# Token lists built by groups of four experts, with the first gathers beside the later groups

### What is the reference?

```python
def reference(x, ...):                       # x: (2, 2048, 128), float32
    xn = layernorm(x)
    # recurrent block on xn: H = 16 heads of dk = 8
    h = rms_norm(xn, ln1_w);  xx = shift(h) - h
    r, k, v, g, w = projections of h + xx * mu_{r,k,v,g,w}
    decay = exp(-exp(w0 + tanh(xw @ wA) @ wB))
    # per token: o = r . (S + u * k v^T);  S = decay * S + k v^T
    o = groupnorm(o) * silu(xg @ Wg)
    s = xn + o @ Wo
    s = s + gelu(rms_norm(s, ln2_w) @ ffn_w1) @ ffn_w2
    # expert block on the same xn: E = 16 experts, FF = 512, each takes its best tokens
    scores = sigmoid(xn @ gate_w.T)          # (4096, 16)
    topk_score, topk_ids = top_k(scores.T, cap)   # cap = 512 tokens for each expert
    xin = xn[topk_ids]
    eo = silu(xin @ gw + gb) * (xin @ up_w + up_b)
    eo = (eo @ down_w + down_b) * topk_score
    m = zeros.at[topk_ids].add(eo) + shared_expert(xn)
    return x + s * silu(m)
```

### What does the change do?

The one-hots and the list matmuls go by groups of four experts over all tokens, not by quarters of the tokens over all experts. After the first group its lists are spread and turned into indices (`list_out(0, 1)`, `idx_out(0, 1)`), the other three groups follow together. GpSimd starts its gathers after the first indices. The slots are split by three arithmetic operations where there were five with integers between. The buffers of expert 0 lie outside the first one-hots, so its first weights are loaded earlier; `selscore` is computed after the slots; the wait for the stored bias sums moves from the head of VectorE's loop to the first two `scale_y`. VectorE's first loop steps go back to the order of the others, without the scans ahead. TensorE's calls around the lists are put in another order, and the spread lists use one bank (`pR[1]`).

```diff
@@ -36,6 +36,7 @@
 NT = TOK // P
 ROW = D + E
 SHIGH, SLOW = 32, 16
+ROUNDER = 1.5 * 2.0 ** 23 * SLOW
 LOW = 14
 ROUNDS = 15
 HIGH_ROUNDS = 8
@@ -154,19 +155,23 @@
         rs = sb("rs", [P, NRS, SEG])
         k_sb, v_sb, ruk, og = (sb(n, [P, SEG])[:, :] for n in ("k_sb", "v_sb", "ruk", "og"))
         r_sb, g_sb, dec, cv = ([sb(f"{n}{i}", [P, SEG])[:, :] for i in range(2)] for n in ("r", "g", "dec", "cv"))
-        x2 = sb("x2", [P, NB, P])
-        h2T = sb("h2T", [P, SEG])
+        x2_h2T = sb("x2_h2T", [P, 2 * SEG])
+        x2 = x2_h2T[:, 0:SEG].rearrange("p (b c) -> p b c", b=NB)
+        h2T = x2_h2T[:, SEG:2 * SEG]
         gl = sb("gl", [P, NF, SEG])
         h2 = gl[:, NF - 1, :].rearrange("p (b c) -> p b c", b=NB)
+        score = sb("score", [P, SEG])[:, :]
         QC = P
         carve, restart = region("second", 9280)
         shs = carve(2, SEG)
         shu = carve(2, SEG)
         down_b = carve(NSEG, P)
         one_a = [carve(SHIGH * QC // 2).bitcast(F16).rearrange("p (g s e) -> p g s e", s=SHIGH, e=4) for _ in range(2)]
-        one_b = [carve(SLOW * QC // 2).bitcast(F16).rearrange("p (g s e) -> p g s e", s=SLOW, e=4) for _ in range(2)]
+        one_b = [ap.bitcast(F16).rearrange("p (g s e) -> p g s e", s=SLOW, e=4)
+                 for ap in (carve(SLOW * QC // 2), x2_h2T[:, :])]
+        w_gu = [carve(2, FF)]
         list_ab = carve(E // 4, SLOW)
         stats = shu[:, :, :].rearrange("p a b -> p (a b)")[:, 0:NT * 6].rearrange("p (i c) -> p i c", c=6)
         gate_pad = one_a[0].rearrange("p g s e -> p (g s e)").bitcast(F32)[:, 0:NSEG * P].rearrange(
@@ -174,21 +179,21 @@
         restart()
         hid = carve(NF, SEG)
         sg = carve(2, SEG)
-        wx = carve(2 * 3, FF).rearrange("p (s k) f -> p s k f", s=2)
+        w_gu.append(carve(2, FF))
+        w_dn = [carve(FF) for _ in range(2)]
         xg_second = carve(2 * NB, ROW).rearrange("p (s b) c -> p s b c", s=2)
-        xinT = carve(2, SEG)
+        xinT = [score, carve(SEG)]
         y = sb("y", [P, 2, NB, P])
         selscore = sb("selscore", [P, SEG])
-        score = sb("score", [P, SEG])[:, :]
         tmp = sb("tmp", [P, 4, SEG])
         gt, eq, eqc, junk = (tmp[:, i, :] for i in range(4))
         sel, posc = eqc, junk
-        xg_tmp = tmp[:, :, :].rearrange("p a b -> p (a b)")[:, 0:2 * NB * ROW].rearrange(
+        xg_tmp = tmp[:, :, :].rearrange("p a b -> p (a b)")[:, 4 * SEG - 2 * NB * ROW:4 * SEG].rearrange(
             "p (s b c) -> p s b c", s=2, b=NB)
-        xg = [xg_second[:, 0], xg_second[:, 1], xg_tmp[:, 0], xg_tmp[:, 1]]
+        xg = [xg_tmp[:, 0], xg_tmp[:, 1], xg_second[:, 0], xg_second[:, 1]]
         ones1 = sb("ones1", [P, 1])
         ones_row = ones1[:, 0:1].to_broadcast([P, SEG])
-        slot_i = tmp[:, 1:4, :].bitcast(I32)
+        slot_t = tmp[:, 1, :]
         slot_f = gt.bitcast(F16)
         pG = [ps(f"pG{i}", [P, SEG]) for i in range(2)]
...
@@ -410,14 +414,15 @@
                 for q in range(NSEG):
                     sp.dma_start(rv[q], xa[:, NB * q:NB * q + NB, :]).then_inc(table_written, 16)
                 spread_v(1)
+                load_gu(0)
                 for c in range(NSEG):
                     sp.wait_ge(pY_taken, EARLY + c + 1)
                     sp.dma_start(moe_sum[c * SEG:(c + 1) * SEG, :].rearrange("(b p) c -> p b c", p=P),
                                  y[:, c % 2, :, :]).then_inc(sum_set[c % 2], 16)
-                sp.wait_ge(list_ready, 1)
-                for e in range(2):
-                    load_gu(e)
-                    load_dn(e)
+                sp.wait_ge(list_ready, E // 4)
+                load_dn(0)
+                load_gu(1)
+                load_dn(1)
                 sp.wait_ge(table_written, TABLE)
                 for p in range(1, NSEG + 1):
                     e0 = 2 * (p - 1)
@@ -540,13 +545,14 @@
                     shared_prod(n, 1)
                     for i in {4: (0,), 5: (1,), 6: (2,)}.get(n, ()):
                         kv(1, i)
+                pool.wait_ge(table_written, TABLE)
                 pool.wait_ge(idx_ready, 1)
-                pool.wait_ge(table_written, TABLE)
                 gather(0, 0, 1, 2, 3)
                 kv(1, 3)
+                gather(1, 0, 1, 2, 3)
                 kv(1, 4)
-                gather(1, 0, 1, 2, 3)
                 kv(1, 5)
+                diff(3)
                 kv(1, 6)
                 kv(1, 7)
                 for t in sum_set:
@@ -554,7 +560,7 @@
                 for p in range(1, NSEG):
                     c, e0 = p + 1, 2 * (p - 1)
-                    if p + 2 < NSEG:
+                    if 1 < p < NSEG - 2:
                         diff(p + 2)
                     gather(e0 + 2, 0, 1, 2, 3)
                     if p >= 2:
@@ -709,7 +715,6 @@
                     link.step(V.tensor_tensor(sel, eqc, gt, ALU.add))
                     link.step(V.tensor_tensor_scan(posc, ones_row, sel, 0.0, ALU.mult, ALU.add))
                     V.tensor_copy(cnt[:, 2:3], posc[:, SEG - 1:SEG]).then_inc(count_ready, 1)
-                    V.tensor_tensor(selscore[:, :], sel, score, ALU.mult).then_inc(selscore_ready, 1)
                     link.step(V.scalar_tensor_tensor(eq, sel, -float(TOK), posc, ALU.mult, ALU.add))
                 def place():
@@ -717,6 +722,7 @@
                     v.wait_ge(total_ready, ROUNDS + 2)
                     link.step(V.tensor_scalar(lim[:, 0:1], pU[1][:, 4:5], TOK - 1.0, None, ALU.add))
                     V.tensor_scalar(gt, eq, lim[:, 0:1], None, ALU.add).then_inc(slot_ready, 1)
+                    V.tensor_tensor(selscore[:, :], sel, score, ALU.mult).then_inc(selscore_ready, 1)
                 def rows_of_scores():
@@ -729,52 +735,53 @@
                 def turn():
                     v.wait_ge(slotT_ready, 1)
-                    V.tensor_copy(slot_i[:, 0, :], pR[0][:, :]).then_inc(slotT_used, 1)
+                    link.step(V.tensor_scalar(slot_t, pR[0][:, :], 0.5 - 0.5 * SLOW, ROUNDER, ALU.add, ALU.add))
+                    link.step(V.tensor_scalar(slot_f[:, 0:NB * P], slot_t, -ROUNDER, 1.0 / SLOW, ALU.add, ALU.mult))
+                    V.scalar_tensor_tensor(slot_f[:, NB * P:2 * NB * P], slot_f[:, 0:NB * P], -float(SLOW), pR[0][:, :],
+                                           ALU.mult, ALU.add).then_inc(slotT_used, 1)
                     v.wait_ge(slotT_used, 1)
-                    link.sig(V.tensor_scalar(slot_i[:, 1, :], slot_i[:, 0, :], 4, None, ALU.logical_shift_right))
-                    link.step(V.tensor_scalar(slot_i[:, 2, :], slot_i[:, 0, :], SLOW - 1, None, ALU.bitwise_and))
-                    link.sig(V.tensor_copy(slot_f[:, 0:NB * P], slot_i[:, 1, :]))
-                    link.step(V.tensor_copy(slot_f[:, NB * P:2 * NB * P], slot_i[:, 2, :]))
-                def onehots(q):
-                    after(v, onehot_used, q - 1)
-                    t = slice(q * QC, (q + 1) * QC)
-                    a, b = one_a[q % 2], one_b[q % 2]
+                def onehots(g, between=None):
+                    after(v, list_ready, g - 1)
+                    a, b = one_a[g % 2], one_b[g % 2]
                     def spread(row, values):
-                        return row.rearrange("p (g e) -> p g e", e=4).unsqueeze(2).to_broadcast(
+                        return row.rearrange("p (t g e) -> p t g e", g=E // 4, e=4)[:, :, g, :].unsqueeze(2).to_broadcast(
                             [P, QC // 4, values, 4])
                     def ramp(values):
                         return iota[:, 0:4 * values].rearrange("p (s e) -> p s e", e=4).unsqueeze(1).to_broadcast(
                             [P, QC // 4, values, 4])
-                    link.sig(V.tensor_tensor(b, spread(slot_f[:, NB * P:2 * NB * P][:, t], SLOW), ramp(SLOW),
-                                             ALU.is_equal))
-                    V.tensor_tensor(a, spread(slot_f[:, t], SHIGH), ramp(SHIGH), ALU.is_equal)
+                    link.sig(V.tensor_tensor(b, spread(slot_f[:, NB * P:2 * NB * P], SLOW), ramp(SLOW), ALU.is_equal))
+                    if between:
+                        between()
+                    V.tensor_tensor(a, spread(slot_f[:, 0:NB * P], SHIGH), ramp(SHIGH), ALU.is_equal)
                     v.wait_ge(linked, link.n)
-                    V.tensor_tensor(b, b, spread(tokval[:, t], SLOW), ALU.mult).then_inc(onehot_ready, 1)
-                def list_out():
-                    v.wait_ge(list_ready, 1)
+                    V.tensor_tensor(b, b, spread(tokval[:, :], SLOW), ALU.mult).then_inc(onehot_ready, 1)
+                def list_out(lo, hi):
+                    v.wait_ge(list_ready, hi)
                     both = pU[1][:, 0:256].rearrange("p (g b f) -> p g f b", g=4, f=4)
-                    link.step(V.tensor_scalar(list_ab, both[:, :, 0, :], own4[:, 0:1], None, ALU.mult))
+                    part = list_ab[:, lo:hi]
+                    link.step(V.tensor_scalar(part, both[:, lo:hi, 0, :], own4[:, 0:1], None, ALU.mult))
```

(122 more changed lines are left out.)

### What did one profiled run look like?

How to read it: one execution, slowest core, us unless ns; L and a number is a source line. 1 busy time by engine, 2 the same in 40 slices (tenths; PEclk the granted TensorE clock), 3 DMA queues, 4 the chain that set the end, 5 groups by cost and what they waited for, 6 DMA issues and landing times.

```text
span 525.2 us, 6252 instructions
## 1 busy us (share of the span) xinstructions
PE 439.3 (84%) x2068; PEld 254.8 (49%) x2068; DVE 389.2 (74%) x750; ACT 274.4 (52%) x452; POOL 281.5 (54%) x205
## 2 busy tenths in 40 slices
PE   0847677776685699999999999999999999999850
PEld 0524244342485254565375375455556556656630
DVE  7675487587983969879969978987986985834317
ACT  3568584473111526564753845756486385356333
POOL 3972194146107836385655837638556576624540
PEclk9979879799899789999999999999999999999985
DMA  8301947000125573294357439329438533333249
GB/s 222 96 0 36 237 109 160 1 1 0 41 67 168 140 178 42 81 200 114 74 134 190 72 91 223 50 74 198 116 72 182 147 79 58 91 66 57 33 72 269
DMA packets 46784, 55.70 MB, mean 106 GB/s; under 512 B 4832, under 2 KB 39072, under 8 KB 45728
## 3 DMA queue, kind: packets, MB, share of 16 engines
q1 hardware_dynamic: 35488, 46.38, 33.7%
q0 software_dynamic: 11264, 8.92, 11.4%
HBM read 42.44 MB, written 12.85 MB: 105 GB/s over the span
## 4 chain that ended last, share of the span: by engine, by line
PE 56%; DVE 25%; ACT 8%; issue 5%; DMA 3%; POOL 1%; POOLq 0%; DVEq 0%; SPq 0%; ACTq 0%
PE pY L1443 8%; PE pG L1431 7%; PE pU L1432 6%; PE pR L1247 5%; DVE state L589 5%; PE pR L1315 5%; PE pR L1307 4%; DVE rs L598 3%; ACT tmp L1117 3%; PE pO L1273 3%; DVE mix L581 2%; PE pG L1326 2%; PE pU L1327 2%; PE pY L1478 2%; DVE state L614 2%
## 5 line engine op out<-in xcount | busy, mean ns | idle before, releaser
L485 POOL DMA_INDIRECT moe_sum<-y,idx x64 | 115.3, 1802 | 96.6 <-DVE y L791 80.0
L589 DVE TENSOR_TENSOR_SCAN state<-dec,state 128x512 f32<-128x512 f32 x64 | 94.1, 1470 | 9.9 <-issue 8.7
L1099 ACT ACTIVATE second<-pG,ex_bias 128x512 f32<-128x512 f32 x64 | 44.1, 690 | 69.7 <-PE pU L1432 69.5
L784 DVE SCALAR_TENSOR_TENSOR second<-pU,ex_bias,second 128x512 f32<-128x512 f32 x64 | 47.3, 740 | 35.0 <-PE pY L1443 25.2
L1431 PE MATMUL pG<-second 128*128 128x512 f32 x128 | 69.4, 625 | 4.2 <-DVE second L784 4.1
L1432 PE MATMUL pU<-second 128*128 128x512 f32 x128 | 66.3, 599 | 0.0
L1443 PEld LDWEIGHTS pY<-second 128*128 128x128 f32 x496 | 57.5, 192 | 12.6 <-issue 7.4
L1443 PE MATMUL pY<-second 128*128 128x128 f32 x496 | 58.5, 276 | 3.2 <-issue 1.6
L473 POOL DMA_INDIRECT second<-row_table,idx x32 | 36.3, 1136 | 32.5 <-DVE idx L775 23.4
L598 DVE TENSOR_TENSOR rs<-r,state 128x512 f32<-128x512 f32 x64 | 45.3, 707 | 5.5 <-PE pO L1273 4.9
L473 POOL DMA_INDIRECT tmp<-row_table,idx x32 | 37.4, 1170 | 9.3 <-issue 9.0
(11 more groups left out here) (196 smaller groups left out, 788.6 us busy)
## 6 DMA issues: line engine op xcount, KB each, us to landing
state<-v_dram SPq DMA_DIRECT2D x8, 2048.0 KB, 12.8
second<-in_ex_gu SPq DMA_DIRECT2D x16, 512.0 KB, 3.8
second<-in_ex_dn SPq DMA_DIRECT2D x16, 256.0 KB, 2.6
row_table<-xa SPq DMA_DIRECT2D x8, 288.0 KB, 9.2
state<-in_x SPq DMA_DIRECT2D x4, 512.0 KB, 5.8
v_dram<-v_sb SPq DMA_DIRECT2D x8, 256.0 KB
moe_sum<-y SPq DMA_DIRECT2D x8, 256.0 KB, 2.3
xa<-in_x SPq DMA_DIRECT2D x8, 256.0 KB, 13.8
```

Of the source, the lines that this page charges most:

```text
L485: G.indirect_dma_start(moe_sum[:, :], bass.IndirectOffsetOnAxis(ap=idx[:, e * NB + q:e * NB + q + 1], axis=0), y[:, e % 2, q, :], None, co ...
L589: V.tensor_tensor_scan(kvS[:, i, 1:SEG + 1], dec[c % 2], kvS[:, i, 1:SEG + 1], kvS[:, i, 0:1], ALU.mult, ALU.add).then_inc(scan_done, 1)
L784: V.scalar_tensor_tensor(hid[:, f, :], pU[f % 2][:, :], ex_bias[:, 1, e * NF + f:e * NF + f + 1], sg[:, f % 2, :], ALU.add, ALU.mult).then ...
L1099: A.activation(sg[:, f % 2, :], pG[f % 2][:, :], ACT.Silu, bias=ex_bias[:, 0, e * NF + f:e * NF + f + 1]).then_inc(sg_ready, 1)
```

### What were the times without the change?

| | |
|---|---|
| time, median of 3 runs | 526.23 us (526.21 to 526.49) |
| profiled execution, its own time | 527.0 us |
| its span in the profile | 525.2 us |
| mean granted TensorE clock | 0.943 |
| PE (TensorE matmul) busy | 439.3 us, 84% |
| DVE (VectorE) busy | 389.2 us, 74% |
| ACT (ScalarE) busy | 274.4 us, 52% |
| POOL (GpSimd) busy | 281.5 us, 54% |
| chain of waits, by engine | PE 56%, DVE 25%, ACT 8%, issue 5%, DMA 3% |

### What happened to the run time?

Run time went down by 1.3%.

The changed kernel takes 519.52 us, median of five runs (514.68 to 521.84), against 526.49 (526.21 to 528.06) for the kernel before it, run in the same rounds. The ratio is 0.9871, with a 95% interval of 0.984 to 0.9903: about 6.8 us faster.

The account below looks back on a forecast made before the run. The prediction took TensorE to end last before the loop and to bound the loop itself. Centring 2.7, first-product wait 4.1 and half-speed matmuls 1.4 summed to about 8 us less: 518.0 us, range 513.5 to 522.5.

Parts of the forecast that it names:

- the centring comes 2.5 to 3 us earlier: Start of main loop: TensorE loses about 3 us of idle time around the old lists; 2.5 to 3 us gained.
- the first product of an expert follows two scans instead of four: First loop step on VectorE: fewer scans ahead of the product, so TensorE's 4.09 us wait should go; the larger term.
- the 1 to 2 us of half-speed matmuls: TensorE behind the wait for an expert's first product: slow-clock matmuls go with that wait, 1 to 2 us.
- gathers leave the path: Before the main loop: group 0 has its indices near 147 us, so gathers no longer delay; no gain of its own.
- the forecast's way to the other side: List building and first stage: GpSimd beside one-hots stretches both, last list later, TensorE waits; about 529 us, slower chance 0.05.
- TensorE carries the gain to the end: Main loop: TensorE, busy 210.56 of 215 us against VectorE's 182.81, should keep the gain despite the moved scans.

### Why the time was right, and one of its reasons was not

**The time.** Forecast were 518.0 us with a range of 513.5 to 522.5, and about 8 us less; measured were 519.52 (0.9871 of the kernel before, 0.984 to 0.9903), about 6.8 us less. Counted in the profiles from the last threshold of the expert search, which stands ahead of all changed computing, the gain is 8.0 us (403.5 to the end, against 411.5).

**The main cause.** The change lets the rows of the first experts be gathered while VectorE still builds the other lists. Held back until all indices are there, the same kernel took 527.72 us, 1.0008 of the kernel before (0.9972 to 1.0045): without the early gathers all is lost. Two things hang on them. The rows are there when TensorE comes to turn them (with late gathers it waited 8.20 us there). And GpSimd's program around the start of the loop, eight gathers, five products and a difference, starts at 142.43 us instead of 159.46 and ends near 164.8, before the third scan, the one that it used to stall, and early enough for the difference that the first product of an expert waits for.

Which of the two weighs more depends on the lists. With lists by groups and late gathers it is the rows: with the gathers held and the products and the difference put early, the second wait was gone and the kernel still took 527.27 us. Against lists by quarters, whose last indices come 5 us sooner, it is GpSimd's program. The kernel before with all the new orders, but lists by quarters and late gathers, reached TensorE's centring matmul as early as the changed kernel (53.66 and 53.27 us behind the last threshold of the search). VectorE then waited 11.93 us for the difference, and expert 0's down matmuls came 5.6 us later than in the changed kernel.

**The forecast that the centring comes 2.5 to 3 us earlier, from less idle time of TensorE around the lists.** It comes 2.85 us earlier, counted from that threshold, 53.27 against 56.12. The size was right. How it comes about was told in part only. TensorE's idle time from the threshold up to that matmul fell by 2.1 us, from 16.9 to 14.8. It was VectorE that came last there (TensorE waited 4.01 us for it), but VectorE had itself waited 3.36 us for TensorE's last list matmuls. The one-hots start 5.2 us earlier (17.8 against 23.0 us after the threshold), with the sums, offsets and transposes ahead of the shared expert's matmuls, 1.9 us of slot operations for 3.4, and two mixes of the recurrence (2.46 us) no longer ahead of them; part of that is given back where GpSimd's products run beside them, as the first group took 6.85 us where a quarter had taken 4.48. And the first scan no longer waits for the stored bias sums. The new orders and this moved wait are enough for the gain: with them, but lists by quarters and late gathers, the matmul stood at 53.66 us, and with the loop order alone at 56.50.

**The forecast that the first product of an expert follows two scans instead of four, one of them of 5.73 us, and so TensorE's 4.09 us wait goes.** The wait went (the matmul starts without a gap), and the 1 to 2 us of half-speed matmuls behind it too: the two pairs behind the gap took 2.08 and 1.91 us and take 1.02 each. But the reason failed. With the four scans put back ahead of the product the changed kernel took 517.61 us (0.9852 of the kernel before, 0.9771 to 0.9933), no slower, and 403.2 us from the threshold to the end against 403.5. TensorE then waited 1.85 us for the product, and without these scans ahead it waits 1.22 and 0.40 us a little further on, so expert 0's down matmuls start as early in both. The 5.73 us scan had been read as part of VectorE's order; it was a scan of 1.27 us that stood while GpSimd ran three products and a difference, 172.47 to 177.17 us in the profile before:

```profile
172.47 3.70 POOL L461 TENSOR_TENSOR state<-state,k_sb 128x512 f32<-128x512 f32 x3
176.14 1.03 POOL L453 TENSOR_TENSOR xx<-hT 128x512 f32<-128x512 f32 x1
```

With these products moved to an earlier place in the kernel before, all four scans took 1.27 to 1.29 us and the wait was 0.48 us, though the time stayed at 526.53 us, since the lists came later. Both cures work, and they do not add: in the kernel before, with GpSimd late, the loop order and an earlier difference took the wait from 4.09 to 0.33 us and the time to 0.9882 (0.9812 to 0.9952).

On such stalls the Trainium skill, SBUF — State Buffer, "Who interferes with whom", says that a VectorE instruction with two inputs in SBUF contends with a GpSimd instruction that reads SBUF, as a lock and not as shared bandwidth. By that the scan and the products would not run side by side, and the trace agrees: 4.7 us of GpSimd's work and 1.27 us of scan make 5.97 us, near the 5.73 us seen.

**The forecast that gathers leave the path.** They did, and this was treated as a remark beside the sum where it was its condition: the list of all groups comes 5 us later than the quarters' did (last indices 50.4 us after the threshold against 45.2). The one-hots end at the same time in both (41.1 and 41.0 us), but TensorE, with bias sums ahead of the last group in its order, starts that group's list matmuls 4.6 us behind them and not 0.9. With the gathers waiting for it, the change would be worth nothing. So the forecast's way to the other side, that both engines stretch and the last list comes later, did come in part (the stretched first group, the later last list), but the loss followed only where the gathers waited for that list.

**The forecast that TensorE carries the gain to the end.** It did, all but about 1 us: counted from the threshold, expert 0's down matmuls start 9.0 us earlier, expert 1's 7.8, and the kernel ends 8.0 earlier, with TensorE busy 210.96 of 215 us in between.

**What stays open.** With all the new orders but lists by quarters and late gathers the kernel before took 519.89 us (0.9863, 0.9798 to 0.9928). The times do not tell it from the changed kernel, while the profiles, one of each, say that the changed kernel is 5.6 us ahead from the threshold to the end. That kernel also lacks the shorter slot operations and the early load of the first weights (TensorE waited 0.45 us for those); they were not tested alone. Nor was the earlier difference tested apart from the loop order.

### What carries over to other kernels?

When a VectorE instruction takes several times the duration of its like, read GpSimd's timeline beside it before its place in the program is blamed: moving the GpSimd work helps only if it lands beside nothing that is on the path (five products moved to an idle stretch of GpSimd made the lists later by about as much as they freed, 526.53 us against 526.8). Start what a slow queue must do as soon as its first inputs exist, even if the whole then ends later. And where the first stage drifts between runs, compare stages from the last operation ahead of what was changed.

### What did the runs show of the hardware that was not expected?

The first stage, up to the last threshold of the search, took two lengths, though its computing is the same in all kernels (the traces have 252 matmul instructions in it in each of the eight). The last threshold stood at 109.40 to 109.70 us in four profiles and at 113.11 to 114.65 in the other four, and the times lie in two bands 4 to 5 us apart whatever the kernel (the kernel before: mostly 526 to 527.5, now and then 522.4 to 523.1). The granted clock goes with it: between 75 and 109 us it was 0.90 in the four profiles with the early threshold and 0.82 to 0.88 in the other four. The rows (window, length, busy time of PE, PEld, DVE, ACT and POOL, clock, DMA share and GB/s) are of the kernel before, of the changed one, and of the changed one with its gathers held, whose program is the same up to there:

```profile
75.00:109.00 34.00, 26.47 (x98) 14.50 (x96) 23.73 (x55) 17.73 (x42) 13.99 (x11) 0.84 0.28 62
```

```profile
75.00:109.00 34.00, 25.99 (x102) 13.48 (x100) 27.63 (x62) 18.06 (x45) 15.02 (x10) 0.90 0.34 78
```

```profile
75.00:109.00 34.00, 27.37 (x98) 14.96 (x97) 23.44 (x56) 17.69 (x41) 13.79 (x11) 0.82 0.34 78
```

In the search TensorE works between waits, and these mean clocks lie between its two levels, 1.2 and 2.4 GHz: part of the stretch was granted at either. That the clock is the cause of the two bands was not tested. The Trainium skill, TensorE: Matmul & The Clock Gate, "What's actually happening", says that the gate looks at activity in windows that run freely and do not start with the kernel, and that the share of slow matmuls therefore differs between runs of one kernel; the 0.90 and 0.82 for the same part of one program agree with that.
